# A selective-scan stage re-ordered: state loop unrolled, small chains stepped between large operations, filter mix on TensorE

## The edit

The filter mix becomes two pairs of matmuls with the gates on a diagonal (`mixer`), which ScalarE copies out of PSUM. The gate's SiLU reads PSUM directly. Chains of small operations are advanced link by link by `Between`, one link of every open chain behind each of the two multiplies of a state. GpSimd waits for the second multiply of the next state in place of the first. The pieces stand at other states, the second half of the routing (`pe_2`, `dve_2c`) one sequence later. The loop is gone: all 16 sequences are written out. At the start the four convolutions go to four PSUM banks.

```diff
+class Between:
+    def __init__(self):
+        self.parts = []
+    def begin(self, part):
+        if next(part, self) is not self:
+            self.parts.append(part)
+    def step(self):
+        for part in list(self.parts):
+            if next(part, self) is self:
+                self.parts.remove(part)
...
+                for c in range(2):
+                    nc.vector.tensor_scalar(k.mixer[:, c, :], k.ident[:, :], k.gates[:, c:c + 1], None, ALU.mult)
...
         def _(pe):
+            def mix(s):
+                pe.wait_ge(silu_done, s + 1)
+                pe.wait_ge(z_done, s * DT + DT)
+                for dt, out in enumerate((psA, psR)):
+                    if dt == 1:
+                        pe.wait_ge(G.taken, min(s + 2, BATCH))
+                        at_least(pe, added, s - 1)
+                        at_least(pe, R.rowed, s - 2)
+                    nc.tensor.matmul(out[:, :], mixer[:, 0, :], pre[:, dt, :], start=True, stop=False)
+                    nc.tensor.matmul(out[:, :], mixer[:, 1, :], pre[:, DT + dt, :], start=False, stop=True).then_inc(mixes, 1)
...
+            for s in range(BATCH):
...
+                    if n == 2 and before:
+                        out(s - 1)
+                    if 1 <= n <= 4 and after:
+                        conv(s + 1, n - 1, psA[:, :])
+                    if n == 5 and older:
+                        places(s - 2)
+                    if n in (5, 6) and after:
+                        conv_z(s + 1, n - 5, psA[:, :])
+                    if n == 8 and after:
+                        mix(s + 1)
+                    if n == 9 and after:
+                        project(s + 1, 1 - b)
+                    if n == 10 and before:
+                        logits(s - 1)
+                    if n == 10 and after:
+                        steps(s + 1, 0)
+                    if n == 11 and after:
+                        steps(s + 1, 1)
...
+            total(LAST, 1, NB - 2)
+            total(LAST, 1, NB - 1)
+            places(LAST - 1)
+            pe.wait_ge(R.rowed, LAST)
+            out(LAST)
...
         def _(act):
-                    nc.scalar.activation(zs[:, b, dt, :], psA[:, :], ACT.Copy).then_inc(emptied, 1)
...
+                nc.scalar.activation(zs[:, b, 0, :], front[0], ACT.Silu).then_inc(z_done, 1)
+                act.wait_ge(emptied, s * 4 + 4)
                 nc.scalar.activation(pre[:, :, :], pre[:, :, :], ACT.Silu).then_inc(silu_done, 1)
-                nc.scalar.activation(zs[:, b, :, :], zs[:, b, :, :], ACT.Silu).then_inc(z_done, 1)
+                act.wait_ge(z_fronted, s * DT + 2)
+                nc.scalar.activation(zs[:, b, 1, :], front[1], ACT.Silu).then_inc(z_done, 1)
                 act.preload_act_table_set("natural_log_exp_and_others")
-                act.wait_ge(silu_done, s + 1)
-                nc.scalar.activation(xc[:, b, :, :], pre[:, 0:DT, :], ACT.Identity, scale=gates[:, 0:1]).then_inc(halved, 1)
+
+            def to_xc(s, b):
+                for dt, front in enumerate((psA, psR)):
+                    act.wait_ge(mixes, s * DT + dt + 1)
+                    nc.scalar.activation(xc[:, b, dt, :], front[:, :], ACT.Copy).then_inc(mixed, 1)
...
+                    if n == 8 and after:
+                        to_xc(s + 1, 1 - b)
+                    if n == 9 and after:
+                        to_low(s + 1)
+                    if n == 9 and before:
+                        R.act_0(nc, act, s - 1, 1 - b, (s - 1) // 2)
+                    if n == 10 and before:
+                        R.act_1(nc, act, s - 1, 1 - b)
+                    if n == 10 and later:
+                        normal(s + 2)
+                    if n == 11 and after:
+                        soften(s + 1)
...
         def _(pool):
-                    pool.wait_ge(dBx_half, s * NB + n + 2)
+                        pool.wait_ge(dBx_done, s * NB + n + 2)
...
-                if n < 8 and there(s, -2):
-                    R.pool_one(pool, s - 2, b, n)
+                    if n >= 8 and there(s - 2):
+                        R.pool_one(pool, s - 2, s % 2, n - 8)
...
         def _(dve):
             chain = Chain(dve, linked)
+            small = Between()
...
-            def mix(s, b):
-                dve.wait_ge(halved, s + 1)
-                nc.vector.scalar_tensor_tensor(out=xc[:, b, :, :], in0=pre[:, 2:4, :], scalar=gates[:, 1:2], in1=xc[:, b, :, :],
-                                               op0=ALU.mult, op1=ALU.add).then_inc(mixed, 1)
...
+            def state(s, n):
...
                 nc.vector.tensor_tensor(psX[:, 0, :], ux[:, 0, :], BC[:, c % SLOTS, 0, n % CHUNK, :], ALU.mult).then_inc(dBx_half, 1)
+                small.step()
+                at_least(dve, h_ready, m)
                 nc.vector.tensor_tensor(psX[:, 1, :], ux[:, 1, :], BC[:, c % SLOTS, 0, n % CHUNK, :], ALU.mult).then_inc(dBx_done, 1)
+                small.step()
...
+            for s in range(BATCH):
...
+                    state(s, n)
+                    if n == 1 and before:
+                        gated(s - 1, 1 - b)
+                    if n == 2 and later:
+                        take(s + 2)
+                        small.begin(N.dve_stats(nc, chain, s + 2))
+                    if n == 3 and before:
+                        add(s - 1)
+                        small.begin(R.norm.dve_stats(nc, chain, s - 1))
+                    if n == 5 and later:
+                        small.begin(normalize(s + 2))
+                    if n == 5 and older:
+                        small.begin(R.dve_2c(nc, dve, chain, s - 2, b))
+                    if n == 6 and before:
+                        small.begin(R.dve_0(nc, dve, chain, s - 1, 1 - b, (s - 1) // 2))
+                    if n == 12 and before:
+                        small.begin(R.dve_2a(nc, dve, chain, s - 1, 1 - b))
+                    if n == 13 and after:
+                        correct(s + 1)
+                    if n == 14 and after:
+                        lengthen(s + 1)
+                    if n == 13 and before:
+                        small.begin(R.dve_2b(nc, dve, chain, s - 1, 1 - b))
+                    if n == 15 and after:
+                        weigh(s + 1, 1 - b)
```

More of the change, by code:

```diff
@@ L99, in weave, with finish @@
                 parts.remove(part)
+class Between:
[8 more added lines that the diff above has]
+                self.parts.remove(part)
+    def finish(self):
+        while self.parts:
+            self.step()
 class Core:
@@ L1214, in scan_stage @@
-        dA_ready, dBx_done, h_ready, hc_ready, y_summed, y_ready, out_summed, added, cleared, z_done, h_half, dBx_half, v_half = map(
-            sem, "dA_ready dBx_done h_ready hc_ready y_summed y_ready out_summed added cleared z_done h_half dBx_half v_half".split())
-        block = st.block()
[L1218 to L1239, removed]
+        linked, setup, normed, flipped, turned, fronted, emptied, z_fronted, z_done, silu_done, mixes, mixed = map(
+            sem, "linked setup normed flipped turned fronted emptied z_fronted z_done silu_done mixes mixed".split())
@@ L1241, in _, with at_least @@
+        block = st.block()
+        LAST = BATCH - 1
+        there = lambda s: 0 <= s < BATCH
+        fronts = [psX[:, 0, :], psX[:, 1, :], ux[:, 0, :], ux[:, 1, :]], [psY[:, 0, :], psY[:, 1, :]]
+        def at_least(eng, signal, count):
+            if count > 0:
+                eng.wait_ge(signal, count)
         @block.sync
@@ L1264, in _, with gather @@
         def _(pe):
+            def gather(s):
+                at_least(pe, R.centred, s - 3)
+                at_least(pe, mixed, (s - 1) * DT)
+                if s == 1:
+                    pe.wait_ge(G.taken, 1)
+                G.pe(nc, pe, s, s % 2, s // 2, psR)
             def flip(s):
                 pe.wait_ge(normed, s + 1)
-                if positive(s):
-                    pe.wait_ge(v_ready, s)
+                at_least(pe, v_ready, s)
                 for j in range(ST):
@@ L1271, in flip, with conv @@
                 last.then_inc(flipped, 1)
[L1273 to L1285, removed]
-                last.then_inc(fronted, 1)
+            def conv(s, g, out):
+                c, dt = g // DT, g % DT
+                pe.wait_ge(turned, s + 1)
+                if s > 0:
+                    at_least(pe, v_ready if g == 0 else emptied, s if g == 0 else s * 4 + g)
+                for t in range(TAPS):
+                    back = (TAPS - 1 - t) * (c + 1)
+                    last = nc.tensor.matmul(out, Wtap[:, c, t, dt * P:(dt + 1) * P], hT[:, PAD - back:PAD - back + SEQ], start=(t == 0), stop=(t == TAPS - 1))
+                last.then_inc(fronted, 1)
@@ new lines, in conv_z @@
+            def conv_z(s, dt, out):
+                if s > 0:
+                    pe.wait_ge(emptied if dt == 0 else z_done, s * 4 + 4 if dt == 0 else s * DT + 1)
```

(168 more changed lines are left out.)

106 lines of the change are left out of this document (33 added, 73 removed).

## The program it belongs to

```python
x1 = _dwconv_silu(x, conv_w1, conv_b1, 1)
x2 = _dwconv_silu(x, conv_w2, conv_b2, 2)
gate = jax.nn.softmax(conv_gates)
xc = gate[0] * x1 + gate[1] * x2
...
delta = jax.nn.softplus(dt + b_dt)
A = -jnp.exp(A_log)
def step(h, inp):
    dlt_t, B_t, C_t, x_t = inp
    dA = jnp.exp(dlt_t[:, :, None] * A)
    h = h * dA + dlt_t[:, :, None] * B_t[:, None, :] * x_t[:, :, None]
    y_t = jnp.einsum('bdn,bn->bd', h, C_t)
    return (h, y_t)
...
y = y + D_param * xT
y = y * jax.nn.silu(jnp.swapaxes(z, 1, 2))
return jnp.einsum('bld,od->blo', y, W_out)
```

## Where the time went without the edit

| what | value |
|---|---|
| time, median of 3 runs | 3381.42 us (3377.65 to 3384.06) |
| the profiled execution's own time | 3378.48 us |
| its span | 3376.5 us |
| VectorE busy | 2165.6 us (64%) |
| TensorE busy | 2479.7 us (73%) |
| ScalarE busy | 1585.6 us (47%) |
| GpSimd busy | 1668.1 us (49%) |
| the four VectorE operations per state, 256 times each | 685, 689, 1209 and 1193 ns |
| GpSimd's product per state | 2353 ns |

### Its profile

How to read it: one execution, slowest core, us unless ns; L and a number is a source line. 1 busy time by engine, 2 the same in 40 slices (tenths; PEclk the granted TensorE clock), 3 DMA queues, 4 the chain that set the end, 5 groups by cost and what they waited for, 6 DMA issues and landing times. The chain is left out here.

```text
span 3376.5 us, 51040 instructions
## 1 busy us (share of the span) xinstructions
PE 2479.7 (73%) x12640; PEld 1761.8 (52%) x12640; DVE 2165.6 (64%) x6388; ACT 1585.6 (47%) x3126; POOL 1668.1 (49%) x1350
## 2 busy tenths in 40 slices
PE   3329996777399955289976877887878778749992
PEld 3229985555398933279852333333333333329992
DVE  4234446766444443335426999999999999964553
ACT  3115554444255532145535666556666565615551
POOL 4644541333344535645423456666655566645451
PEclk9999998777599976589988999899989998879996
DMA  9137771111277732267733433333433333327776
GB/s 304 45 106 221 217 213 59 42 49 32 79 220 217 222 95 77 58 201 222 214 107 107 132 126 127 127 126 128 133 119 133 126 126 121 130 71 225 220 218 179
DMA packets 268801, 478.95 MB, mean 142 GB/s; under 512 B 37453, under 2 KB 181803, under 8 KB 268560
## 3 DMA queue, kind: packets, MB, share of 16 engines
q1 hardware_dynamic: 225280, 405.41, 40.4%
q0 software_dynamic: 34816, 68.00, 5.6%
q10 hardware_dynamic: 8592, 4.33, 0.4%
HBM read 383.22 MB, written 98.54 MB: 143 GB/s over the span
## 5 line engine op out<-in xcount | busy, mean ns | idle before, releaser
L1496 POOL TENSOR_TENSOR ssm_HC<-ssm_H,ssm_BC 128x1024 f32<-128x1024 f32 x256 | 602.3, 2353 | 522.0 <-DVE ssm_psX L1558 471.6
L1321 PE MATMUL ssm_psY<-ssm_HC,ident 128*128 128x512 f32 x1024 | 531.4, 647 | 174.4 <-POOL ssm_HC L1496 172.9
L1321 PEld LDWEIGHTS ssm_psY<-ssm_HC,ident 128*128 128x128 f32 x1024 | 194.7, 201 | 439.5 <-POOL ssm_HC L1496 225.8
L1429 ACT ACTIVATE ssm_dA<-ssm_delta,A 128x511 f32<-128x511 f32 x512 | 332.3, 708 | 105.9 <-DVE ssm_delta L1533 89.5
L1566 DVE TENSOR_TENSOR_SCAN ssm_H<-ssm_dA,ssm_psX 128x512 f32<-128x512 f32 x256 | 309.6, 1209 | 4.3 <-issue 2.5
L1568 DVE TENSOR_TENSOR_SCAN ssm_H<-ssm_dA,ssm_psX 128x512 f32<-128x512 f32 x256 | 305.5, 1193 | 0.0
L397 POOL DMA_INDIRECT xslots<-att_r_xn,att_r_idx x128 | 126.5, 988 | 255.6 <-DVE att_r_idx L377 219.2
L1283 PE MATMUL ssm_psA<-ssm_hT,Wtap 128*128 128x512 f32 x512 | 234.3, 600 | 3.0 <-ACT ssm_pre L1390 2.3
L801 POOL DMA_INDIRECT a_back<-a_yr,a_to_row x144 | 139.8, 971 | 161.8 <-DVE a_yr L876 124.8
L801 POOL DMA_INDIRECT b_back<-b_yr,b_to_row x144 | 139.8, 971 | 160.9 <-DVE b_yr L876 123.3
L801 POOL DMA_INDIRECT d_back<-d_yr,d_to_row x144 | 139.7, 970 | 153.9 <-DVE d_yr L876 120.5
(11 more groups left out here) (516 smaller groups left out, 5900.3 us busy)
## 6 DMA issues: line engine op xcount, KB each, us to landing
ssm_BC<-bc_rows SPq DMA_DIRECT2D x128, 1024.0 KB
a_W<-in_l_pack SPq DMA_DIRECT2D x72, 514.0 KB
b_W<-in_l_pack SPq DMA_DIRECT2D x72, 514.0 KB
c_W<-in_l_pack SPq DMA_DIRECT2D x72, 514.0 KB
d_W<-in_l_pack SPq DMA_DIRECT2D x72, 514.0 KB
a_xs<-xslots SPq DMA_DIRECT2D x72, 131.0 KB
b_xs<-xslots SPq DMA_DIRECT2D x72, 131.0 KB
c_xs<-xslots SPq DMA_DIRECT2D x72, 131.0 KB
```

The source lines that it names most:

```text
L1321: last = nc.tensor.matmul(psY[:, dt, :], k.ident[:, :], HC[:, n % RP, dt, :], start=(n == 0), stop=(n == NB - 1))
L1429: last = nc.scalar.activation(dA[:, n % RA, dt, 1:], delta[:, b, dt, 1:], ACT.Exp, scale=A[:, dt, n:n + 1])
L1496: nc.gpsimd.tensor_tensor(HC[:, n % RP, :, :], H[:, n % RH, :, :], BC[:, n // CHUNK % SLOTS, 1, n % CHUNK:n % CHUNK + 1, :].to_broadcast([ ...
```

## Expected

VectorE was taken to set the pace, busy 190.83 of 200 us. Gains of 21, 54, 8 and perhaps 5 us made 88; less 20 us for waits and 2 for the tail, 66 us remained: 3315 us, between 3285 and 3355.

## On the chip

The kernel now needs 2.6% more time.

The changed kernel takes 3470.52 us (median of 8 runs, 3463.68 to 3474.23) against 3380.86 us for the kernel before in the same comparison: ratio 1.0261, 95% interval 1.0249 to 1.0273. It is slower by 2.6%, where 3315 us was forecast. The profiled execution's span went from 3376.5 to 3466.0 us, by 89.5 us. By the starts of the gating multiply (L1543 before, L1573 after) that splits into 10.1 us less before the first of the 16 (1886.1 and 1876.0 us), 99.4 us more between the first and the last (1104.9 and 1204.3 us), and 0.2 us behind them. So the loss arises in the sequences, 6.6 us in each.

What follows compares the result with a forecast made beforehand.

Steps and rivals of the forecast that it cites:

- the mix of the two filters taken away: On VectorE the mix takes 1.28 us plus a 0.16 us wait; removing it was to save 21 us in 15 sequences.
- about 30 dependent links: VectorE's small dependent operations, set singly between large multiplies: 0.12 us saved each, 3.6 us per sequence, 54 us in 15.
- the start: Filling four banks at the start was to save perhaps 5 us.
- the loop's: The unrolled code was to lose the waits for issue before L1558, saving 8 us.
- the allowance for new waits: Deducted for added TensorE matmuls and late results from ScalarE and TensorE: 1.3 us per sequence, 20 us in all.
- the places: VectorE waits for them from TensorE after state 5, where convolutions pile up; covered by the 20 us allowance.
- soften: ScalarE does it one step earlier, right behind the copies and both normalizations; covered by the 20 us allowance.
- the case where these waits cost over 6 us per sequence: New VectorE waits on ScalarE and TensorE exceed the 5 us spared per sequence; kernel near 3400 us; chance of slower 0.08.
- The four matmuls of the mix: TensorE's extra work per sequence, about 2.4 us; with sequences of 69 us it would be near nine tenths busy.
- the exponential of state 14: On ScalarE, it may come late because soften's work moves one step earlier; covered by the 20 us allowance.

## Afterwards

### Why the prediction was wrong

The kernel took 3470.5 us where 3315 was forecast and 3380.9 stood before. The main cause of the loss: VectorE now takes up results of other engines at a state where these have not got to them. In each sequence it stops for the root of a normalization (62.6 us in 14 sequences), for the router's places (16.3 us) and for the router's scores (94.3 us), 173 us together. With nothing but these readers moved two or so states later, the kernel took 1.0017 of the time before in place of 1.0261; 2.44 of the 2.61% lost were back. That is about 82 of the 173 us. In that kernel VectorE still waits 79 us between the first and the last gating multiply, for later links of the same chain, and loses 26 us to collisions with GpSimd.

**The gains were sized about right.** The prediction gave VectorE's path 69 us per sequence, by the mix of the two filters taken away and about 30 dependent links shortened by 0.12 us each, 75 us in all. In the trace a steady sequence without its idle times is 69.0 us, against 73.7 before, and between the first and the last gating multiply VectorE's path is 64 us shorter. The links' part was tried: with 18 of them back in one go that path rose to 71.5 us, by 2.5 us where 2.2 had been expected. Ahead of the first gating multiply 10 us were gained, where 5 were put for the start, and the other waits of VectorE became 7 us shorter, where 8 were put for the loop's. That is 81 of the 88 us forecast, against 170 us that the three new waits cost in the same stretch.

**The step that failed is the allowance for new waits, "1.3 us per sequence, 20 us in all".** Over 12 us per sequence came. The prediction had named the places (VectorE reading TensorE's results after state 5, where the convolutions pile up; soften, the chain on ScalarE that makes the step sizes, close behind the normalizations) and put the case where these waits cost over 6 us per sequence at 8 in 100. It did not follow a single result from its producer to its reader. The trace of the kernel before gave what was needed. Two pairs of its lines show the root and the scores, each as produced and as first read:

```profile
2365.28 0.20 ACT L195 ACTIVATE ssm_n_root<-ssm_n_root 128x4 f32<-128x4 f32 x1
2369.49 0.16 DVE L202 SCALAR_TENSOR_TENSOR ssm_n_newton<-ssm_n_root 128x4 f32<-128x4 f32 x1
...
2369.95 0.95 PE L301 MATMUL ssm_psR<-gate_w,ssm_r_xnT 128*128 128x8 f32 x8
2373.60 0.17 DVE L327 TENSOR_REDUCE ssm_r_top<-ssm_psR 128x4 f32<-128x32 f32 x1
```

The root was done 4.0 us before VectorE read it (2365.5 and 2369.5 us), and the scores 2.7 us (2370.9 and 2373.6 us). The change moves the reader of the root from state 9 to state 5 but ScalarE's root only from 7 to 5, and the scores' matmul from state 9 to 12 but their reader only from 10 to 12. A state without small operations lasts 3.4 us there, so two states and one state less are more than either margin.

**TensorE's new work was under-sized and in the wrong place.** The four matmuls of the mix were put at 2.4 us; they take 3.44 us (2320.00 to 2323.44 us). The prediction weighed them against TensorE's share of busy time. But they stand between the gate and the projection, on the way to soften and the scores. With the mix given back to VectorE, 1.3 us more work for the engine that was held to set the pace, the ratio fell from 1.0261 to 1.0188. Part of that may be TensorE's clock: the sum ahead of the scores then took 1.98 us, in place of 3.0 to 3.7 us at half the granted clock, and the two parts were not tried apart.

**The waits belong together.** With only the scores read later, the ratio was 1.0134, and part of the time not returned had moved to waits for soften and for the exponential of state 14, as the prediction had feared of that exponential. With only root, scales and places read later it was 1.008: the mix then ended 42.6 us after the last large multiply ahead of a sequence in place of 46.9. In the changed kernel TensorE's queue holds it behind a sum that, through GpSimd's product, waits for VectorE's state 7; with these readers later TensorE waits there no more. So a stop of VectorE ahead of state 7 delays the scores, and with them its next stop. With five of the chains back in one go the ratio rose to 1.0343, although VectorE reached state 7 at the same time: TensorE, behind a wait of 2.68 us in place of 1.96, summed at half its granted clock, and the mix ended at 48.7 us. That this is the whole of the 0.8% was read from the trace, not tried by itself.

**Where the gain is to be had.** With all readers later and soften back behind the exponential for state 14, the same work took 0.9929 of the time before. So re-ordering, spreading and the mix are worth something together once the readers stand right. GpSimd's later wait, the unrolled loop and the later second half of the routing are in that kernel too, so they do not by themselves make it slower than the kernel before; what each costs or gives alone was not tried. The rest up to the forecast 0.98 shows in that kernel's trace as a wait of 2.4 us per sequence for the exponential of state 15 and as 24 us of collisions between VectorE and GpSimd. That these two are all was not tried.

### What to carry to other kernels

When work in a software pipeline is shifted between engines, list for each result the place of its producer and of its reader, with the finishing time from the trace, before any busy time is summed; a reader without slack left VectorE idle here for the whole lateness of the result, 6.8 us per sequence for the scores. Work taken off the fullest engine is no gain if it lands in the chain that this engine waits for: the mix, moved from VectorE to TensorE, cost 0.7% here. A wait that vanishes when its reader is moved has to be looked for again at the next reader of the same chain.

### What the runs showed of the hardware

A VectorE operation of four elements can take as long as a whole GpSimd operation. In the kernel with readers and soften later, the scalar_tensor_tensor on 128x4 values (L202) starts 0.01 to 0.02 us behind GpSimd's product in 11 sequences and ends with it: 2.35 us in place of 0.15. With only the readers later it does so in 12 sequences. In the changed kernel the same operation starts 0.08 to 0.16 us before the product and takes 0.15 us. The Trainium skill, page "SBUF — State Buffer", section "Who interferes with whom", states that a VectorE instruction with two inputs in SBUF contends with a GpSimd instruction that reads SBUF, and that the order of issue decides which of two such instructions blocks. Both inputs of L202 lie in SBUF, and the trace agrees, with 2.35 us for both instructions where L202 starts second and 0.15 us where it starts first.

TensorE's granted clock fell to 0.50, the lower of its two levels (1.2 of 2.4 GHz), behind waits of TensorE: with five chains in one go, TensorE waited 1.16 us, summed for 1.98 us, waited 2.68 us, and the next four matmul records took 3.57 us in place of 1.98. In the changed kernel, with 0.65 and 1.96 us of waiting at the same places, the sum took 1.98 us in 12 of 14 sequences. But ahead of the scores in that kernel one wait of 1.94 us, for ScalarE, is followed by a sum of 3.65 us with a granted clock of 0.50. So the length of the last wait alone does not tell here where the clock falls. The Trainium skill, page "TensorE: Matmul & The Clock Gate", section "HAM oscillation — how this bites in real kernels", describes how waits between bursts of matmuls make the next burst start at the lower clock. By that a wait in TensorE's queue costs more than its own length, and here the trace agrees, with 1.6 us on top of the 2.68 us and 1.7 us on top of the 1.94 us.
